# The relu of the attention logits moves from ScalarE into VectorE's dot product

**Trace summary.** The page is one execution under the profiler, slowest core; times in us unless marked ns, Lnnn a source line. Parts: engine busy times, 40 slices in busy tenths (PEclk is TensorE's granted clock), DMA queues, the critical chain, the costliest instruction groups (busy, mean ns, idle before and its releaser), DMA issues.

```text
span 3752.2 us, 89886 instructions
## 1 busy us (share of the span) xinstructions
PE 3256.2 (87%) x16822; PEld 2611.1 (70%) x16823; DVE 2704.5 (72%) x9076; ACT 2666.2 (71%) x8154; POOL 1947.2 (52%) x1958
## 2 busy tenths in 40 slices
PE   3899999999999998796999999999999724599993
PEld 2788888888888887575777777777776524366662
DVE  4488888888888887785888888888888797112112
ACT  1399999999999997535999999999998523121210
POOL 1176666666666663035777777777774025211110
PEclk9999999999999999998999999999999855799997
DMA  5265555555555553006666666666664453121215
GB/s 133 72 146 136 136 136 136 136 136 136 136 136 136 136 136 80 11 0 169 155 151 153 151 151 152 152 151 152 151 152 102 85 139 90 54 87 64 75 54 147
DMA packets 306981, 450.94 MB, mean 120 GB/s; under 512 B 53204, under 2 KB 244869, under 8 KB 306922
## 3 DMA queue, kind: packets, MB, share of 16 engines
q0 software_dynamic: 94336, 247.57, 26.1%
q1 hardware_dynamic: 212586, 202.75, 22.7%
HBM read 399.95 MB, written 49.87 MB: 120 GB/s over the span
## 4 chain that ended last, share of the span: by engine, by line
PE 50%; issue 17%; DVE 16%; DVEq 6%; ACT 4%; SPq 3%; DMA 2%; POOL 1%; ACTq 1%; POOLq 0%
PE ps L919 12%; PE ps L885 9%; PE ps L1015 6%; PE ps L1005 6%; DVE zs L1305 4%; PE ps L864 4%; PE ps L899 3%; PE ps L895 3%; PE ps L907 2%; PE ps L926 2%; DVE zs L1288 2%; DVEq L1248 2%; PE ps L839 1%; DVE nlog L1288 1%; ACT ST L747 1%
## 5 line engine op out<-in xcount | busy, mean ns | idle before, releaser
L635 POOL DMA_INDIRECT xj<-xl_table,src_step x1760 | 1727.4, 981 | 736.7 <-issue 418.0
L919 PE MATMUL ps<-XR,ST 128*128 x3520 | 956.6, 394 | 98.8 <-ACT ST L747 70.5
L885 PE MATMUL ps<-xj,Es 128*125 128x258 f32 x3520 | 917.6, 383 | 4.5 <-ACT Es L717 2.1
L1288 DVE CUSTOM_DVE_ANT_0 zs<-zs,att_relu 128x256 f32<-128x256 f32 x1760 | 782.1, 481 | 9.6 <-ACT zs L711 4.3
L919 PEld LDWEIGHTS ps<-XR,ST 128*128 128x128 f32 x3520 | 600.8, 190 | 246.7 <-issue 199.1
L885 PEld LDWEIGHTS ps<-xj,Es 128*125 128x125 f32 x3520 | 621.3, 188 | 103.6 <-DVE HD L1263 22.7
L1305 DVE TENSOR_TENSOR zs<-xj,ps 128x514 f32<-128x514 f32 x880 | 602.2, 684 | 69.9 <-PE ps L919 57.7
L1263 DVE SCALAR_TENSOR_TENSOR HD<-HD,resc,ps 125x258 f32 x880 | 423.4, 481 | 266.1 <-PE ps L885 194.8
L711 ACT ACTIVATE zs<-zs 128x512 f32<-128x512 f32 x880 | 545.7, 620 | 27.1 <-issue 13.1
L724 ACT ACTIVATE mpos<-dst_b,node_off 125x256 f32<-125x256 f32 x880 | 438.9, 499 | 30.6 <-DMA ST<-ea_rows 30.4
L1279 DVE CUSTOM_DVE_ANT_0 mk<-mpos,ps,old_min 125x256 f32<-125x256 f32 x880 | 419.9, 477 | 46.4 <-issue 17.9
(11 more groups left out here) (243 smaller groups left out, 4010.8 us busy)
## 6 DMA issues: line engine op xcount, KB each, us to landing
dst_b<-dst_rows SPq DMA_DIRECT2D x880, 128.0 KB
xj<-xl_table,src_step POOLq DMA_INDIRECT x1760
XR<-in_L_ffn_w SPq DMA_DIRECT2D x16, 1024.0 KB, 7.8
ST<-ea_rows SPq DMA_DIRECT2D x880, 2.0 KB
xl_table<-XL SPq DMA_DIRECT2D x10, 1128.8 KB
tok_buf<-mpos SPq DMA_DIRECT2D x1, 7869.0 KB
XR<-tok_buf SPq DMA_DIRECT2D x8, 903.0 KB
y_tok<-mpos SPq DMA_DIRECT2D x1, 6144.0 KB
```

Of the source, the lines that this page charges most:

```text
L635: g.indirect_dma_start(xj[:, s, u, :], None, xl_table[l], bass.IndirectOffsetOnAxis(src_step[:, u, k:k + 1], 0)).then_inc(s_xj[s], 16)
L885: mm = t.matmul(ps[0:PB, 6, 0:WT], Es[:, s, u, :], xj[:, r, u, :], start=u == 0, stop=u == G - 1)
L919: mm = t.matmul(ps[:, 2 * s + u, 0:W], ST[:, r, u * P:(u + 1) * P], XR[:, bass.ds(blocks[j], 1), :].rearrange("p o w -> p (o w)"), start=T ...
L1288: return v.tensor_tensor_reduce(zs[:, s, u, 0:D], zs[:, s, u, 0:D], att_relu[:, :], 1.0, zs[:, s, u, D:W], ALU.mult, ALU.add, nlog[:, r, u ...
```

**Starting point.**

| | before |
|---|---|
| time, median of 3 runs (range) | 3752.55 us (3752.45 to 3755.05) |
| the profiled execution: time, span | 3754.45 us, 3752.2 us |
| TensorE matmul busy | 3256.2 us (87%) |
| VectorE busy | 2704.5 us (72%) |
| ScalarE busy | 2666.2 us (71%) |
| GpSimd busy | 1947.2 us (52%) |

**Computes.**

```python
xl = x @ Wl
xr = x @ Wr
ee = eattr @ We
xj = xl[src]
h = jax.nn.leaky_relu(xj + xr[dst] + ee, SLOPE)
logits = h @ att
m = jax.ops.segment_max(logits, dst, n)
ex = jnp.exp(logits - m[dst])
denom = jax.ops.segment_sum(ex, dst, n)
alpha = ex / denom[dst]
out = jax.ops.segment_sum(xj * alpha[:, None], dst, n)
```

**Patch.** ScalarE's relu of `zs` is dropped. VectorE's two dot products become `scalar_tensor_tensor` with an accumulated output: the maximum with zero, times the attention row, summed into a new small tile `ndot`. The sum no longer begins at column D; one more VectorE instruction, which waits for the second dot product by a semaphore, adds column D of both groups to give `nlog`.

```diff
+        ndot = sb("ndot", [P, 2, G])
...
-                    if live(k, 2, STEPS):
-                        s = (j - 2) % 2
-                        act.wait_ge(s_zs, base + k - 1)
-                        a.activation(zs[:, s, :, 0:D], zs[:, s, :, 0:D], ACT.Relu).then_inc(s_relu, 1)
...
-                    def weighted(u):
-
+                    if live(k, 2, STEPS):
+                        s = (j - 2) % 2
+                        dve.wait_ge(s_zs, base + k - 1)
+                        if reused(k, 2, 2) or l:
+                            dve.wait_ge(s_nlog, base + k - 2)
+                        for u in range(G):
+                            ins = v.scalar_tensor_tensor(zs[:, s, u, 0:D], zs[:, s, u, 0:D], 0.0, att_relu[:, :], ALU.max, ALU.mult,
+                                                         accum_out=ndot[:, s, u:u + 1])
+                        ins.then_inc(s_dot, 1)
+                    if live(k, 2, STEPS):
                         s, r = (j - 2) % 2, (j - 2) % 4
-                        return v.tensor_tensor_reduce(zs[:, s, u, 0:D], zs[:, s, u, 0:D], att_relu[:, :], 1.0, zs[:, s, u, D:W],
-                                                      ALU.mult, ALU.add, nlog[:, r, u:u + 1])
-
-                    if live(k, 2, STEPS):
-                        dve.wait_ge(s_relu, base + k - 1)
+                        dve.wait_ge(s_dot, base + k - 1)
                         if reused(k, 2, 4) or l:
                             dve.wait_ge(s_lbc, base + k - 5)
-                        weighted(0)
-                    if live(k, 2, STEPS):
-                        weighted(1).then_inc(s_nlog, 1)
+                        v.tensor_tensor(nlog[:, r, :], ndot[:, s, :], zs[:, s, :, D], ALU.add).then_inc(s_nlog, 1)
```

More of the change, by code:

```diff
@@ L334, in program @@
         s_tick = sem("s_tick")
-        s_st, s_z, s_mpos, s_zs, s_relu, s_nlog, s_lbc, s_min, s_et, s_etT, s_e, s_agg, s_acc = (
-            sem(n) for n in ("s_st", "s_z", "s_mpos", "s_zs", "s_relu", "s_nlog", "s_lbc", "s_min", "s_et", "s_etT",
+        s_st, s_z, s_mpos, s_zs, s_dot, s_nlog, s_lbc, s_min, s_et, s_etT, s_e, s_agg, s_acc = (
+            sem(n) for n in ("s_st", "s_z", "s_mpos", "s_zs", "s_dot", "s_nlog", "s_lbc", "s_min", "s_et", "s_etT",
                              "s_e", "s_agg", "s_acc"))
```

**Estimate beforehand.** TensorE was taken to bound layer 0 at 2.78 us a step, ScalarE layer 1. A VectorE ring lengthened to 2.95 us loses 75 us in layer 0, layer 1 gains 10: 65 us slower, 3818 us, range 3755 to 3880.

**After the run.** The edit cost 1.9% of the run time.

The changed kernel took 3827.16 us (median of 4 runs, 3822.54 to 3829.79) against 3753.80 us for the kernel before in the same series: a ratio of 1.0192, 95% interval 1.018 to 1.0204, or 73 us more. The profiled execution has a span of 3824.6 us, 72.4 us over the span before. From the first `zs` addition of a layer to its last, layer 0 went from 1282.8 to 1318.4 us (187.22 to 1470.01 before, 189.03 to 1507.47 after) and layer 1 from 1155.7 to 1189.3 us (1728.08 to 2883.80, 1768.11 to 2957.40). So 69 of the 72 us lie inside the two loops, about half in each.

A forecast was written before the change was run, and what follows sets the result against it.

The forecast's parts named there:

- the ring: Layer 0 loop: VectorE log weights, TensorE transposes, VectorE masked minimum, next log weights; 2.68 us a turn, 0.10 under TensorE's pace.
- other side: If own wait costs under 0.1 us, the ring hides behind TensorE, layer 1 gains 0.1 us a step: near 3705 us.
- The price: Own wait on VectorE in layer 0, sized by another waiting instruction: 16.5 us idle over 64 times, 0.26 us each.
- VectorE takes over the pace: Layer 1: VectorE, from 2.37 to about 2.64 us busy of a 2.73 step, replaces ScalarE as limit; 10 us gained.
- The count: Layer 1 loop: ScalarE busy 1122 of 1200 us, VectorE 1043; from this 10 us gained was counted.
- The stop at each loop turn for the register load: Layer 1: VectorE also stops at each loop turn to load registers; no size of its own was given.

**Why the forecast hit the time and missed the cause.**

The forecast was 3818 us, 65 us slower, and 3827.16 us was measured, 73 us slower. The direction and the engine were right, the place was not: the sum agreed by chance.

The main cause of the measured outcome is one wait. VectorE now waits for its own second dot product before it adds the linear part (column D), and in the last of the eight unrolled steps this stops it from issuing the loop's bookkeeping and the register load of the next turn ahead of time. Put into the kernel before by itself, with the relu still on ScalarE and no instruction added, that wait in the last step took the time to 3824.63 us, 70 of the 73 us. Left out of the changed kernel in that step alone, together with the addition behind it, it gave 65 of them back (3761.83 us). In layer 0 the loop's bookkeeping on VectorE starts 0.24 us after the second dot product begins in the kernel before and 0.90 us after it in the changed one, in the median of 54 turns; those 0.66 us are nearly all of the 0.68 us by which a turn of eight steps grew (23.37 to 24.05 us). In layer 1 it is 0.35 and 0.90 us, 0.55 of the 0.62 us by which the turn grew (21.00 to 21.62 us). Over the turns this makes 37 and 33 us.

Step by step:

- *The relu on ScalarE is no part of the ring that runs close behind TensorE's pace in layer 0.* The runs agree: the dot products of the kernel before waited 4.3 us in all for it, and with the relu moved and neither addition nor wait, the kernel took 3744.73 us, 10 us under before. The forecast's "other side", 3705 us if the wait were nearly free, was too hopeful: this run, with no wait and no addition at all, is 40 us above it.
- *The two dot products cost about the same in their new form.* Mis-sized: 421 ns for one instead of 481.
- *The own wait and the addition lengthen the ring through VectorE and TensorE by 0.27 us, to 2.95 us, over TensorE's 2.78 us, in all 440 steps of layer 0, for 75 us.* This is the step that failed. From the masked minimum to the log weights it went from 1.37 to 1.45 us, 0.08 us more, and a round of the ring was 2.76 us instead of 2.68, still under TensorE's 2.78. The price came from an instruction in another stage that sat idle 0.26 us before it; there VectorE's queue ran two instructions of its own in the gap (0.04 and 0.02 us, with pauses around them). Here no such instruction stood between, the gap was 0.03 us, and the shorter dot products paid for most of the addition. With the wait put into the kernel before in the seven other steps alone, layer 0 did not move (a turn of 23.34 us against 23.38).
- *In layer 1 VectorE takes over the pace, and 10 us are gained.* Wrong in sign: layer 1's loop went from 1155.7 to 1189.3 us, 34 us lost, and VectorE, busy 89% of it, did not become the limit. The count had taken a window of 1200 us for the loop, 44 us too long: in the loop alone VectorE was busy 2.30 of 2.63 us a step before and 2.40 of 2.70 after, and no row gave the 10 us. The stop at each loop turn for the register load was named there as a fixed price; it was the part that changed. By itself, the rest of the change was nearly neutral in layer 1: with addition and wait left out of the last step, a turn took 21.03 us, against 21.00 before.

What stays open: about 7 us remain when the last step is relieved, most of them in layer 0 (a turn of 23.46 us against 23.37), and how far ScalarE's relief and how far the shorter dot products pay for the seven other additions in layer 1 was not separated.

**What to carry to other kernels.**

In this kernel a wait of VectorE for its own result, put into seven of eight steps, cost nothing in layer 0, where TensorE sets the pace, and 0.49 us a turn in layer 1. One such wait just ahead of the loop turn cost 0.70 and 0.60 us a turn, as it stands ahead of work that the engine's queue would have done during its last instructions: the loop's bookkeeping and a register load. Before adding one, look at what is issued behind it, in the chain of waits and not by the releaser of the next instruction, and keep the last step of an unrolled body free of it. A price taken from another stage's idle time should be split into its parts before it is multiplied by 440.

**What the runs showed of the hardware that was not expected.**

VectorE's issuing ran ahead of its arithmetic: in the kernel before, the loop's bookkeeping began 0.24 us after the start of a dot product behind which a 0.69 us addition was still to run, and the 0.59 us register load began 0.46 us after that addition had started instead of 0.86 (1022.80 to 1023.26, against 1023.90 to 1024.76 with the wait).

The gap of an own wait was not one number: 0.03 us between the accumulator read of the new dot product and the addition, 0.22 us between that of the old one and `zs` (1011.35 to 1011.57), both waits for the instruction directly ahead. The chain of waits shows one difference. In the changed kernel it has no instruction between the dot products and the addition (1023.71), while with the wait put into the kernel before, VectorE's queue runs two instructions of its own (0.04 us at 1023.51 and 0.05 us at 1023.60) between the end of the dot product (1023.48) and `zs` (1023.69). That these make up the longer gap is read from the trace; no run moved them.
